# Normalising in the fourth slot and the low part in the fifth behind a block's own

## The chip, the cores and the metric

The kernel runs on one core of one Trainium2 chip. The metric is the device time of one execution in microseconds (us). Before the change it is 1390.27 us, the median of 3 runs (1390.03 to 1390.48). The engines are called by their short names: PE (TensorE), DVE (VectorE), ACT (ScalarE), POOL (GpSimd) and SP (SyncE, which issues DMAs).

## The reference

```python
x = x + gnn(layernorm(x), edges, weights, W_self, W_neigh, bias)     # 3125 nodes, 256 features, 50000 edges
x = x + ffn(layernorm(x))

def ffn(h):                                                          # 30 times, one after the other
    h = h + 0.01 * tanh(h)
    h = h * sigmoid(h)
    h = (h - mean(h)) * rsqrt(var(h) + 1e-5) * ln_w + ln_b
    h = h @ W.T + b
```

The change concerns the 30 layers of `ffn` alone. The mean and the variance are taken over the 256 features of a node.

## The kernel before, in words

The first 600 us or so normalise x, gather the source rows of all edges, sum them by destination and form the rows that enter the layers. The rest is the layer part.

**Blocks.** The nodes are cut into 7 blocks (NG) of 448 columns. A block is held transposed: features on the 128 partitions, in two chunks, nodes along the free axis. 30 layers of 7 blocks make 210 blocks in sequence, numbered b. Block b of a layer is made from block b - 7.

**Slots.** Every engine runs through slots q = 0 to 216, each in its own program order, and the engines meet at semaphores. `ffn_slots` writes slots 0 to 7 one by one, then a loop of 14 slots a turn (14 turns), then slots 204 to 216. Slots 210 to 216 make the last rows. In slot q each engine works on several blocks, each some slots behind its own:

- PE (`slot`, L1014): the two chunks of the product of block q (`chunk`, L945, 12 matmuls at L953), then the column sums of block q - 2 (`column_sums`, L974, matmuls at L994), then the factors of block q - 3 are spread over the partitions by four transposes (`spread_factors`, L998, recorded at L825).
- ACT (`slot`, L525): two tanh of block q (L495), the silu of block q - 1 (L505), the squared means of block q - 2 (L523), the squares of block q - 1 (L515, L516 or L518).
- DVE (`slot`, L803): the sums of block q - 2 transposed (L778), u of block q (L763), block q - 3 normalised into hnT (L782), squares of block q - 1 added (L788, every second block), and the high part of block q - 3, the same product rounded to f16 in hiT (L793).
- POOL (`slot`, L421): in three slots of fourteen the two silu chunks of block q - 1 are added (`add_silu`, L402), so that PE has fewer column sums; then the factors of block q - 2: variance (L409), plus epsilon (L411), to the power -0.5 (L414); then the low part of block q - 4, hnT - hiT in f16 (`low_part`, L419). In seven slots near the two ends a bias is added to residual rows (L393).

**What sets the order.** `wait_block(eng, s, q, d)` (L277) makes an engine wait in slot q until a semaphore counts block q - d. The product of block q reads hiT and loT of block q - 7, and its first matmul waits for both (`s_hi`, `s_lo`, L950 and L951). hnT, hiT, loT and sT have seven buffers; rstep, the factors, has two, and so has psF, where they are spread. DVE multiplies from psF. In the trace, loT appears as `gath`, hiT as `iota_f`, hnT as `work`, sT as `numT`, uT and sqT as `gath`, since they lie in those tensors.

Of the kernel before, what the change touches and what calls it, by code (L numbers as in the profile page):

```python
# [31 lines left out]
ALU = mybir.AluOpType  # L32
# [4 lines left out]
def gnn_ffn_kernel(nc, x, src, dst, edge_weight, w_self, w_neigh, gnn_bias, ln_w, ln_b, w_ffn, b_ffn, out):  # L37
# [11 lines left out]
    GT = 4  # L49
    NG = NT // GT  # L50
# [22 lines left out]
    with ExitStack() as ctx:  # L73
        def sb(name, shape, dt=F32):
            return ctx.enter_context(nc.sbuf_tensor(name, shape, dt))
# [58 lines left out]
        pair = sb("pair", [128, B])  # L134
        mean2 = sb("mean2", [128, 2, GT])
        vstep = sb("vstep", [128, 2, GT])
        rstep = sb("rstep", [128, 2, GT])
        lnb_mat = sb("lnb_mat", [128, KC, P])
        st = sb("st", [P, NT, 6])
        mv = sb("mv", [P, NT, 2])  # L140
# [7 lines left out]
        mhalf = sb("mhalf", [128, GT])  # L148
# [8 lines left out]
        psF = ps[:, 4:6, :]  # L157
# [69 lines left out]
        s_rs = sem("rstd_ready")  # L227
# [45 lines left out]
        def lagged(q, d):  # L273

            return not isinstance(q, int) or 0 <= q - d < K_LAST

        def wait_block(eng, s, q, d):  # L277

            if not isinstance(q, int) or q - d >= 0:
                eng.wait_ge(s, q - d + 1 if isinstance(q, int) else q + (1 - d))  # L280
# [64 lines left out]
        @block.gpsimd  # L345
        def _(pool):
            nc.gpsimd.memset(ident[:], 0.0).then_inc(s_pool, 1)
            pool.wait_ge(s_pool, 1)
            nc.gpsimd.affine_select(out=ident[:], in_=ident[:], compare_op=ALU.not_equal, fill=1.0, base=0,
                                    pattern=[[-1, 128]], channel_multiplier=1).then_inc(s_ident, 1)  # L350
            nc.gpsimd.memset(neighT[:, :, C:C + 1], 1.0 / (SHIFT * C)).then_inc(s_cst, 1)
            nc.gpsimd.iota(iota_f[:], pattern=[[1, SPAN]], base=0, channel_multiplier=0,
                           allow_small_or_imprecise_dtypes=True).then_inc(s_cst, 1)
            nc.gpsimd.memset(mhalf[:], -0.5).then_inc(s_cst, 1)
            nc.gpsimd.memset(eps4[:], LN_EPS).then_inc(s_eps, 1)

            pool.wait_ge(s_cst, 3)
            for g in range(NG):
                rows = rows_of(g)
                pool.wait_ge(s_var, g + 1)  # L360
                nc.gpsimd.tensor_tensor(rstd[:, rows], var[:, rows], mhalf[0:P, :], ALU.pow).then_inc(s_rec0, 1)
                pool.wait_ge(s_rec0, 2 * g + 1)
                nc.gpsimd.tensor_tensor(sd[:, rows], mv[:, rows, 0], rstd[:, rows], ALU.mult).then_inc(s_rec0, 1)
                pool.wait_ge(s_rec0, 2 * g + 2)
                nc.gpsimd.tensor_scalar(shift[:, rows], sd[:, rows], -1.0, SHIFT, ALU.mult, ALU.add).then_inc(s_rec, 1)

            pool.wait_ge(s_ln1w, 16 * NG)
            with pool.Fori(0, BODIES) as i:
                for seg in range(SEGS):

                    pool.wait_ge(s_idx, i * SEGS + (seg + 1))
                    pool.sem_inc(s_go, 1)
                    for r in range(seg * SEG, (seg + 1) * SEG):
                        nc.gpsimd.indirect_dma_start(  # L374
                            out=gath[:, r, :], out_offset=None, in_=ln1_dram[:, :],
                            in_offset=bass.IndirectOffsetOnAxis(ap=idx[:, r:r + 1], axis=0)).then_inc(s_g[r], 16)


            def layer_step(g):
                if g < NG:  # L380
                    pool.wait_ge(s_ss, (g + 1) * GT)
                    nc.gpsimd.tensor_scalar(ssq[:, rows_of(g)], ssq[:, rows_of(g)], EPS_NORM ** 2, None, ALU.max).then_inc(s_pool, 1)
                    pool.wait_ge(s_pool, g + 2)
                    nc.gpsimd.tensor_tensor(norm[:, rows_of(g)], ssq[:, rows_of(g)], mhalf[0:P, :], ALU.pow).then_inc(s_norm, 1)
                if 1 <= g <= NG:
                    n = g - 1
                    pool.wait_ge(s_var, NG + n + 1)
                    nc.gpsimd.tensor_tensor(rstd[:, rows_of(n)], var[:, rows_of(n)], mhalf[0:P, :], ALU.pow).then_inc(s_rstd1, 1)


            def bias_residual(g):
                pool.wait_ge(s_first, g + 1)
                nc.gpsimd.tensor_tensor(x_sb[:, rows_of(g), :], x_sb[:, rows_of(g), :],  # L393
                                        bff_bc[:, :].unsqueeze(1).broadcast_to([P, GT, C]), ALU.add).then_inc(s_xb, 1)

            def add_silu(q, i):

                if adds_silu(i - 1):
                    for c in range(KC):
                        wait_block(pool, s_silu[c], q, 1)  # L400
                    wait_block(pool, s_sum2, q, 4)
                    nc.gpsimd.tensor_tensor(pair[:, :], sT[:, (i - 1) % NG, 0, :], sT[:, (i - 1) % NG, 1, :], ALU.add).then_inc(s_sp, 1)  # L402
                else:
                    pool.sem_inc(s_sp, 1)

            def rstd_of(q, b, r):
                wait_block(pool, s_sumT, q, b)
                wait_block(pool, s_m2, q, b)
                nc.gpsimd.tensor_tensor(vstep[:, r, :], stats_of(r, 16), mean2[:, r, :], ALU.subtract).then_inc(s_v, 1)  # L409
                wait_block(pool, s_v, q, b)  # L410
                nc.gpsimd.tensor_tensor(vstep[:, r, :], vstep[:, r, :], eps4[:, :], ALU.add).then_inc(s_ve, 1)  # L411
                wait_block(pool, s_ve, q, b)
                wait_block(pool, s_fac, q, b + 2)
                nc.gpsimd.tensor_tensor(rstep[:, r, :], vstep[:, r, :], mhalf[:, :], ALU.pow).then_inc(s_rs, 1)  # L414

            def low_part(q, b, g):
                wait_block(pool, s_hn, q, b)
                wait_block(pool, s_hi, q, b)
                nc.gpsimd.tensor_tensor(loT[:, g, :, :], hnT[:, g, :, :], hiT[:, g, :, :], ALU.subtract).then_inc(s_lo, 1)  # L419

            def slot(q, i):  # L421
                if isinstance(q, int) and q in BIAS_AT:
                    bias_residual(BIAS_AT.index(q))
                if lagged(q, 1):
                    add_silu(q, i)
                if lagged(q, 2):
                    rstd_of(q, 2, (i - 2) % 2)
                if lagged(q, 4):
                    low_part(q, 4, (i - 4) % NG)

            pool.wait_ge(s_cst, 3)
            ffn_slots(slot, pool, layer_step)

        @block.scalar
# [105 lines left out]
        def _(dve):  # L540
# [239 lines left out]
            def normalize(q, b, r, g):  # L780
                wait_block(dve, s_fac, q, b)
                nc.vector.tensor_tensor(strips(hnT[:, g, :, :]), strips(sT[:, g, :, :]), factors(r), ALU.mult).then_inc(s_hn, 1)  # L782
# [9 lines left out]
            def high_part(q, b, r, g):  # L792
                nc.vector.tensor_tensor(strips(hiT[:, g, :, :]), strips(sT[:, g, :, :]), factors(r), ALU.mult).then_inc(s_hi, 1)  # L793
# [9 lines left out]
            def slot(q, i):  # L803
                if isinstance(q, int) and q == 0:
                    nc.vector.memset(psS, 0.0).then_inc(s_sums0, 1)
                if lagged(q, 2):
                    sums_to_columns(q, 2, (i - 2) % 2)
                if lagged(q, 0):
                    sum_u(q, i)
                else:  # L810
                    result(q - K_LAST, 0)
                    result(q - K_LAST, 1)
                if lagged(q, 3):
                    normalize(q, 3, (i - 3) % 2, (i - 3) % NG)
                if lagged(q, 1):
                    add_squares(q, i)
                if lagged(q, 3):
                    high_part(q, 3, (i - 3) % 2, (i - 3) % NG)

            ffn_slots(slot, dve, layer_step)  # L820

# [1 line left out]
        def _(pe):  # L823
            def transpose(o, i, n):
                return nc.tensor.transpose(o, i, ident[0:n, 0:n])  # L825
# [169 lines left out]
                                              start=(n == 0), stop=(n == len(parts) - 1), tile_position=(0, 32 * j))  # L995
                mm.then_inc(s_sum2, 1)

            def spread_factors(q, b, r):  # L998

                wait_block(pe, s_rs, q, b)  # L1000
                wait_block(pe, s_hi, q, b + 2)
                for n in range(GT):
                    mm = transpose(psF[:, r, n * 128:(n + 1) * 128], rstep[:, r, n:n + 1].broadcast_to([128, 128]), 128)
                mm.then_inc(s_fac, 1)

            def main(q, i, d):
# [7 lines left out]
            def slot(q, i):  # L1014
                main(q, i, 0)
                main(q, i, 1)
                if lagged(q, 2):
                    column_sums(q, i, 2, (i - 2) % 2, (i - 2) % NG)
                if lagged(q, 3):
                    spread_factors(q, 3, (i - 3) % 2)  # L1020

            pe.wait_ge(s_w16, 2)
            ffn_slots(slot, pe)
# [23 lines left out]
```

## Time and profile before

| | us |
|---|---|
| median of 3 runs | 1390.27 |
| profiled execution | 1389.26 |
| its span | 1387.4 |
| PE busy | 1201.6 (87%) |
| POOL busy | 1150.7 (83%) |
| DVE busy | 1009.2 (73%) |
| ACT busy | 774.3 (56%) |

The span runs from the first to the last instruction of one profiled execution. Busy times are sums over a whole span with a gather part (POOL and PE slowly fed) and a layer part (all four engines nearly full). The stretch that matters here is therefore the layer part alone, from about 598 us on. A matmul record lasts until its result has drained, so records overlap, and the distance of two starts says more than a duration.

### The profile page before, as it was taken

Reading aid. Unit: us, or ns where it says so; the run is one execution under the profiler, and the core shown is the slowest. Engines: PE = TensorE matmul, PEld = TensorE weight load, DVE = VectorE, ACT = ScalarE, POOL = GpSimd, SP = SyncE. Lnnn points to the kernel's source line nnn. Section 1 sums busy time; section 2 is a strip of 40 time slices with the busy share of each in tenths; the row PEclk is TensorE's granted clock in tenths of the full one; section 3 lists DMA queues with packets and bytes.
Section 4 is the critical chain, followed back from the end, with each engine's and each line's share of the span. In section 5 each row is a group of like instructions: output and inputs, shape, how many; then the busy total and the mean of one; then the engine's idle time right before and its main releaser. Section 6 shows DMA issues by size and latency. Waiting matters only on the chain.

```text
span 1387.4 us, 33310 instructions
## 1 busy us (share of the span) xinstructions
PE 1201.6 (87%) x10912; PEld 865.6 (62%) x10913; DVE 1009.2 (73%) x1937; ACT 774.3 (56%) x1533; POOL 1150.7 (83%) x1336
## 2 busy tenths in 40 slices
PE   0788787878788787589999999999999999999997
PEld 0777776777777677455555555555555555555556
DVE  8443333333333336789999999999999999999986
ACT  4100000000000003879989989989999999999982
POOL 4777777777777773599999999999999999999996
PEclk9655555555555559799999999999999999999999
DMA  8333333333333330000000000000000000000003
GB/s 242 105 107 107 104 106 107 104 106 107 105 106 107 104 106 12 1 2 2 0 0 0 0 0 0 0 0 0 0 0 0 0 0 0 0 0 0 0 1 94
DMA packets 24244, 63.64 MB, mean 46 GB/s; under 512 B 7561, under 2 KB 9268, under 8 KB 24150
## 3 DMA queue, kind: packets, MB, share of 16 engines
q0 software_dynamic: 18816, 51.41, 12.9%
q1 hardware_dynamic: 4894, 10.72, 2.6%
q10 hardware_dynamic: 442, 0.65, 0.2%
q14 instruction: 78, 0.64, 0.2%
q8 instruction: 14, 0.23, 0.1%
HBM read 56.33 MB, written 6.41 MB: 45 GB/s over the span
## 4 chain that ended last, share of the span: by engine, by line
PE 48%; POOL 25%; issue 14%; ACT 5%; DVE 4%; DMA 1%; DVEq 1%; POOLq 1%; ACTq 0%
PE ps L953 26%; POOL gath L374 19%; PE ps L825 8%; PE ps L994 7%; PE ps L880 5%; ACT numT L505 4%; POOL rstep L414 3%; PE ps L894 1%; PE ps L969 1%; DMA x_sb<-in_x_dram 1%; DVE y_sb L723 1%; POOL vstep L411 1%; DVE x_sb L730 1%; POOL vstep L409 1%; DMA gath<-ln_scratch,idx 1%
## 5 line engine op out<-in xcount | busy, mean ns | idle before, releaser
L374 POOL DMA_INDIRECT gath<-ln_scratch,idx x392 | 371.9, 949 | 125.9 <-issue 120.1
L880 PE MATMUL ps<-onehot,gath 128*128 128x64 f32 x1568 | 338.3, 401 | 94.6 <-DVE onehot L663 64.0
L880 PEld LDWEIGHTS ps<-onehot,gath 128*128 128x128 f32 x1568 | 329.0, 313 | 114.2 <-DVE onehot L663 76.5
L419 POOL TENSOR_TENSOR gath<-work,iota_f 128x896 f16<-128x896 f32 x210 | 398.3, 1897 | 0.7 <-DVE iota_f L793 0.7
L953 PE MATMUL ps<-iota_f,w 128*128 128x448 f16 x1624 | 374.3, 353 | 0.0
L495 ACT ACTIVATE gath<-ps,bcol 128x448 f32<-128x448 f32 x406 | 254.8, 628 | 78.2 <-PE ps L953 77.9
L470 ACT COPY lnT<-ps 128x224 f32<-128x224 f32 x28 | 9.7, 346 | 455.8 <-PE ps L825 455.8
L505 ACT ACTIVATE numT<-gath,bcol 128x448 f32<-128x448 f32 x406 | 246.7, 657 | 0.0
L953 PEld LDWEIGHTS ps<-iota_f,w 128*128 128x128 f16 x1624 | 159.1, 98 | 114.0 <-issue 0.7
L782 DVE TENSOR_TENSOR work<-numT,ps 128x896 f32<-128x896 f32 x210 | 225.0, 1072 | 6.1 <-PE ps L825 6.1
L414 POOL TENSOR_TENSOR rstep<-vstep,mhalf 128x4 f32<-128x4 f32 x210 | 212.3, 1011 | 17.5 <-POOL vstep L411 2.2
L793 DVE TENSOR_TENSOR iota_f<-numT,ps 128x896 f16<-128x896 f32 x210 | 225.3, 1073 | 0.0
L763 DVE TENSOR_TENSOR gath<-ps,gath 128x896 f32<-128x896 f32 x210 | 221.1, 1053 | 2.8 <-ACT gath L495 2.8
L953 PE MATMUL ps<-gath,w 128*128 128x448 f16 x812 | 220.1, 353 | 0.0
L669 DVE TENSOR_TENSOR numT<-numT,ps 128x128 f32 x196 | 56.4, 288 | 179.5 <-PE ps L880 179.3
L663 DVE TENSOR_SCALAR onehot<-iota_f,dstT,wT 128x64 f32<-128x64 f32 x394 | 107.9, 332 | 91.1 <-issue 81.5
L825 PE MATMUL ps<-ident,rstep 128*128 128x128 f32 x840 | 137.4, 286 | 28.8 <-POOL rstep L414 28.8
L825 PEld LDWEIGHTS ps<-ident,rstep 128*128 128x128 f32 x840 | 86.7, 137 | 68.1 <-POOL rstep L414 37.0
L953 PEld LDWEIGHTS ps<-gath,w 128*128 128x128 f16 x812 | 79.6, 98 | 74.4 <-issue 0.4
L994 PE MATMUL ps<-numT,ones_c 128*32 128x112 f32 x2640 | 98.4, 267 | 7.4 <-ACT gath L516 3.8
L994 PE MATMUL ps<-gath,ones_c 128*32 128x112 f32 x2520 | 100.6, 262 | 1.1 <-ACT gath L518 0.7
L778 DVE STREAM_TRANSPOSE stats<-ps 128x128 f32<-128x128 f32 x210 | 65.4, 312 | 48.8 <-PE ps L994 43.5
(124 smaller groups left out, 1098.7 us busy)
## 6 DMA issues: line engine op xcount, KB each, us to landing
gath<-ln_scratch,idx POOLq DMA_INDIRECT x392, 2.7
ln_scratch<-work SPq DMA_DIRECT2D x7, 448.0 KB, 6.3
x_sb<-in_x_dram SPq DMA_DIRECT2D x7, 384.0 KB, 7.8
out_dram<-x_sb SPq DMA_DIRECT2D x7, 384.0 KB
x_sb<-in_x_dram ACTq DMA_DIRECT2D x7, 60.0 KB, 8.0
out_dram<-x_sb SPq DMA_DIRECT2D x7, 60.0 KB
w_raw<-in_L_gnn_W_self_dram SPq DMA_DIRECT2D x1, 256.0 KB, 11.5
w_raw<-in_L_gnn_W_neigh_dram SPq DMA_DIRECT2D x1, 256.0 KB, 11.7
```

The lines of the kernel that those rows point to most:

```text
L374: nc.gpsimd.indirect_dma_start(out=gath[:, r, :], out_offset=None, in_=ln1_dram[:, :], in_offset=bass.IndirectOffsetOnAxis(ap=idx[:, r:r + ...
L414: nc.gpsimd.tensor_tensor(rstep[:, r, :], vstep[:, r, :], mhalf[:, :], ALU.pow).then_inc(s_rs, 1)
L419: nc.gpsimd.tensor_tensor(loT[:, g, :, :], hnT[:, g, :, :], hiT[:, g, :, :], ALU.subtract).then_inc(s_lo, 1)
L495: nc.scalar.activation(uT[:, i % 2, c, :], psZ[:, (i % 2) * KC + c, 0:B], ACT.Tanh, bias=zero_col[:, 0:1] if first else bcol[:, c:c + 1], ...
L505: nc.scalar.activation(sT[:, (i - 1) % NG, c, :], uT[:, (i - 1) % 2, c, :], ACT.Silu, bias=zero_col[:, 0:1] if first else bcol[:, c:c + 1] ...
L763: nc.vector.tensor_tensor(uT[:, i % 2, :, :], psZ[:, (i % 2) * KC:(i % 2 + 1) * KC, 0:B], uT[:, i % 2, :, :], ALU.add).then_inc(s_u, 1)
L782: nc.vector.tensor_tensor(strips(hnT[:, g, :, :]), strips(sT[:, g, :, :]), factors(r), ALU.mult).then_inc(s_hn, 1)
L793: nc.vector.tensor_tensor(strips(hiT[:, g, :, :]), strips(sT[:, g, :, :]), factors(r), ALU.mult).then_inc(s_hi, 1)
L825: return nc.tensor.transpose(o, i, ident[0:n, 0:n])
L880: mm = nc.tensor.matmul(psB[:, j % 2, c * W:(c + 1) * W], rows, onehot[:, j % 2, h, :], start=(h == 0), stop=(h == 1))
L953: mm = nc.tensor.matmul(psZ[:, (i % 2) * KC + d, 0:B], w16[:, wp, c, d * 128:(d + 1) * 128], (loT if part else hiT)[:, g, c, :], start=(n ...
L994: mm = nc.tensor.matmul(o, ones_c[:, row, :], nodes[:, j, :, :], start=(n == 0), stop=(n == len(parts) - 1), tile_position=(0, 32 * j))
```

## The change

The factors of block b are spread in slot b + 4 (before b + 3), normalising and the high part follow in slot b + 4 (before b + 3), and the low part in slot b + 5 (before b + 4). rstep gets seven buffers (NG), and POOL's wait ahead of L414 is for the spreading of block b - 6 (before b - 2).

```diff
-        rstep = sb("rstep", [128, 2, GT])
+        rstep = sb("rstep", [128, NG, GT])
...
-            def rstd_of(q, b, r):
+            def rstd_of(q, b, r, g):
...
-                wait_block(pool, s_fac, q, b + 2)
-                nc.gpsimd.tensor_tensor(rstep[:, r, :], vstep[:, r, :], mhalf[:, :], ALU.pow).then_inc(s_rs, 1)
+                wait_block(pool, s_fac, q, b + NG - 1)
+                nc.gpsimd.tensor_tensor(rstep[:, g, :], vstep[:, r, :], mhalf[:, :], ALU.pow).then_inc(s_rs, 1)
...
-                    rstd_of(q, 2, (i - 2) % 2)
-                if lagged(q, 4):
-                    low_part(q, 4, (i - 4) % NG)
+                    rstd_of(q, 2, (i - 2) % 2, (i - 2) % NG)
+                if lagged(q, 5):
+                    low_part(q, 5, (i - 5) % NG)
...
-                if lagged(q, 3):
-                    normalize(q, 3, (i - 3) % 2, (i - 3) % NG)
+                if lagged(q, 4):
+                    normalize(q, 4, (i - 4) % 2, (i - 4) % NG)
                 if lagged(q, 1):
                     add_squares(q, i)
-                if lagged(q, 3):
-                    high_part(q, 3, (i - 3) % 2, (i - 3) % NG)
+                if lagged(q, 4):
+                    high_part(q, 4, (i - 4) % 2, (i - 4) % NG)
...
-            def spread_factors(q, b, r):
+            def spread_factors(q, b, r, g):
...
-                    mm = transpose(psF[:, r, n * 128:(n + 1) * 128], rstep[:, r, n:n + 1].broadcast_to([128, 128]), 128)
+                    mm = transpose(psF[:, r, n * 128:(n + 1) * 128], rstep[:, g, n:n + 1].broadcast_to([128, 128]), 128)
...
-                if lagged(q, 3):
-                    spread_factors(q, 3, (i - 3) % 2)
+                if lagged(q, 4):
+                    spread_factors(q, 4, (i - 4) % 2, (i - 4) % NG)
```

Inside the loop each engine keeps its order of operations within a slot; what changes is the block that an operation works on. The order below shows what moves visibly. On POOL, in the slots just ahead of the loop and in its first slots (L393 is the bias on residual rows, L419 the low part, L280 a register instruction that works out a count to wait for):

```order
@@ -83,5 +83,4 @@
 L411 TENSOR_TENSOR vstep<-vstep,eps4 128x4
 L414 TENSOR_TENSOR rstep<-vstep,mhalf 128x4
-L419 TENSOR_TENSOR gath<-work,iota_f 128x896
 L393 TENSOR_TENSOR x_sb<-x_sb,bff_bc 112x1024
 L409 TENSOR_TENSOR vstep<-stats,mean2 128x4
```

The first low part comes one slot later. In the first slots of the loop, the rows of the kernel after are:

```order
 L409 TENSOR_TENSOR vstep<-stats,mean2 128x4
 L411 TENSOR_TENSOR vstep<-vstep,eps4 128x4
 L280 REGISTER_ALU
 L414 TENSOR_TENSOR rstep<-vstep,mhalf 128x4
 L280 REGISTER_ALU
 L419 TENSOR_TENSOR gath<-work,iota_f 128x896
```

and of the kernel before, for the same slot:

```order
 L409 TENSOR_TENSOR vstep<-stats,mean2 128x4
 L411 TENSOR_TENSOR vstep<-vstep,eps4 128x4
 L414 TENSOR_TENSOR rstep<-vstep,mhalf 128x4
 L419 TENSOR_TENSOR gath<-work,iota_f 128x896
```

A register instruction stands ahead of L414 in three slots of a turn (before in one) and ahead of L419 in two (before in none). On PE the last spreading moves behind a further group of last rows (L969), near the end of the program:

```order
@@ -375,4 +374,5 @@
 L969 MATMUL ps<-w16,iota_f 112x256 x4
 L969 MATMUL ps<-w16,gath 112x256 x2
+L825 MATMUL ps<-ident,rstep 128x128 x4
 L969 MATMUL ps<-w16,iota_f 112x256 x4
 L969 MATMUL ps<-w16,gath 112x256 x2
```

The factors of the last block are spread one slot later there.

## Rows read from the trace of the kernel before

**Rows 1.** Busy time by stretch: stretch, length, engines, granted clock, DMA share, GB/s.

```profile
597.73:1335.95 738.22, 720.31 (x8377) 426.36 (x8376) 696.52 (x889) 666.21 (x1284) 689.95 (x835) 1.00 0.00 0
1335.95:1359.38 23.43, 18.39 (x211) 10.78 (x210) 18.77 (x25) 18.06 (x36) 22.46 (x25) 1.00 0.01 2
1359.38:1387.40 28.02, 21.90 (x239) 20.88 (x237) 18.24 (x26) 3.34 (x7) 17.17 (x16) 1.00 0.40 116
```

**Rows 2.** Waits (total, times, longest), then timeline: start, us, instruction, idle before.

```profile
PE ps L825 <- POOL rstep L414: 24.2, 46, 2.1
...
907.67 0.65 PE L825 MATMUL ps<-ident,rstep 128*128 128x128 f32 x4 [0.37 <-POOL rstep L414]
...
909.44 0.20 POOL L409 TENSOR_TENSOR vstep<-stats,mean 128x4 f32<-128x4 f32 x1
...
912.82 0.20 POOL L409 TENSOR_TENSOR vstep<-stats,mean 128x4 f32<-128x4 f32 x1
...
924.68 0.20 POOL L411 TENSOR_TENSOR vstep<-vstep,eps 128x4 f32<-128x4 f32 x1
925.04 1.01 POOL L414 TENSOR_TENSOR rstep<-vstep,mhalf 128x4 f32<-128x4 f32 x1 [0.16 <-POOL vstep L411]
...
959.82 0.65 PE L825 MATMUL ps<-ident,rstep 128*128 128x128 f32 x4 [0.38 <-POOL rstep L414]
```

**Rows 3.** Timeline of a slot without a pair addition, 1001 to 1009 us.

```profile
1001.01 0.59 PEld L953 LDWEIGHTS ps<-iota_f,w 128*128 128x128 f16 x4
...
1003.59 0.63 ACT L495 ACTIVATE gath<-ps,bcol 128x448 f32<-128x448 f32 x1 [0.26 <-PE ps L953]
...
1004.13 1.21 ACT L505 ACTIVATE numT<-gath,bcol 128x448 f32<-128x448 f32 x2
...
1004.77 0.58 PEld L953 LDWEIGHTS ps<-iota_f,w 128*128 128x128 f16 x4
1004.88 0.92 PE L953 MATMUL ps<-iota_f,w 128*128 128x448 f16 x4
1005.25 0.19 ACT L523 ACTIVATE mean<-stats 128x4 f32<-128x4 f32 x1
...
1005.58 0.20 POOL L409 TENSOR_TENSOR vstep<-stats,mean 128x4 f32<-128x4 f32 x1
...
1005.86 0.20 POOL L411 TENSOR_TENSOR vstep<-vstep,eps 128x4 f32<-128x4 f32 x1
...
1006.14 1.01 POOL L414 TENSOR_TENSOR rstep<-vstep,mhalf 128x4 f32<-128x4 f32 x1
...
1007.11 1.90 POOL L419 TENSOR_TENSOR gath<-work,iota_f 128x896 f16<-128x896 f32 x1
...
1007.27 1.07 DVE L793 TENSOR_TENSOR iota_f<-numT,ps 128x896 f16<-128x896 f32 x1
...
1008.33 0.58 PEld L953 LDWEIGHTS ps<-iota_f,w 128*128 128x128 f16 x4
```

**Rows 4.** Timeline of the next slot, with a pair addition, 1007 to 1012 us.

```profile
1007.88 1.22 ACT L505 ACTIVATE numT<-gath,bcol 128x448 f32<-128x448 f32 x2
...
1009.23 1.14 POOL L402 TENSOR_TENSOR pair<-numT 128x448 f32<-128x448 f32 x1 [0.21 <-issue]
...
1010.32 0.20 POOL L409 TENSOR_TENSOR vstep<-stats,mean 128x4 f32<-128x4 f32 x1
...
1010.88 1.02 POOL L414 TENSOR_TENSOR rstep<-vstep,mhalf 128x4 f32<-128x4 f32 x1
...
1011.88 1.90 POOL L419 TENSOR_TENSOR gath<-work,iota_f 128x896 f16<-128x896 f32 x1
...
1011.95 0.13 PEld L825 LDWEIGHTS ps<-ident,rstep 128*128 128x128 f32 x1 [0.61 <-POOL rstep L414]
1011.96 0.32 PE L825 MATMUL ps<-ident,rstep 128*128 128x128 f32 x1 [0.37 <-POOL rstep L414]
```

**Rows 5.** Timeline near the end, a bias addition and the wait behind it.

```profile
1341.45 2.37 POOL L393 TENSOR_TENSOR x_sb<-x_sb,bff_bc 112x1024 f32<-112x1024 f32 x1
...
1345.40 0.65 PE L825 MATMUL ps<-ident,rstep 128*128 128x128 f32 x4 [2.09 <-POOL rstep L414]
```

**Rows 6.** Busy time by stretch, just ahead of the layers.

```profile
540.00:560.00 20.00, 13.71 (x58) 12.43 (x58) 19.58 (x76) 12.93 (x45) 8.38 (x11) 1.00 0.00 0
560.00:580.00 20.00, 9.10 (x65) 7.43 (x64) 15.77 (x53) 15.43 (x36) 8.07 (x8) 0.64 0.00 1
```

## The prediction, made before the changed kernel ran

> **What bounds the kernel now.** I read the stretches first, then the chain of waits and the waits, then one stretch of the timeline instruction by instruction. [rows 1] cut the span into what the change touches: 738.22 us of layer loop (597.73 to 1335.95), in which PE is busy 720.31 us, POOL 689.95 us, DVE 696.52 us and ACT 666.21 us at a granted clock of 1.00, then 23.43 us with the last bias additions, then 28.02 us of last rows. Nothing before block 0 of the layers is touched.
>
> The loop repeats every 14 slots. Two spread transposes (L825) of the same place in that pattern begin at 907.67 and 959.82 [rows 2], so a round takes 52.15 us, 3.73 us a slot. PE's own work in it: weight loads of the first chunk begin at 1001.01, 1004.77 and 1008.33 [rows 3], so a slot whose column sums take 32 records of L994 (16 matmuls) is 3.76 us and one with 24 records is 3.56 us. A round has four of the long ones (i - 2 in 1, 5, 9, 13) and ten short: 4 x 3.76 + 10 x 3.56 = 50.64 us. The missing 1.51 us a round is the wait in front of L825 for POOL's L414, 24.2 us in 46 waits [rows 2]. Those waits stand behind POOL's pair additions (L402, 1.14 us), three to a round. POOL without a wait needs 3.38 us a slot (909.44 to 912.82 [rows 2]) and 1.09 us more with a pair (1009.23 to 1010.32 [rows 4]), so 14 x 3.38 + 3 x 1.09 = 50.6 us a round. PE and POOL are nearly level, and between them the path has little play.
>
> **The change, part by part.**
>
> 1. Spreading block b a slot later (slot b + 4). The 210 x 4 transposes are the same number at the same place in PE's slot, so no work is added. The wait for L414 gets a whole slot of slack, more than the 0.37 us left over at 1011.96 [rows 4]. Gain at most 1.51 us a round.
>
> 2. Seven buffers of factors. POOL's L414 for block b now waits for the spreading of block b - 6; PE did that before POOL gets there. In three places of a round the count needs a register instruction ahead of L414 and in two ahead of L419, against one before. L411 and L414 begin 0.28 us apart (1005.86, 1006.14 [rows 3]), but 0.36 us where the register instruction stands today (924.68, 925.04 [rows 2]). So 0.08 us for each of the four added ones; half of them are in even slots, which will turn out to be the path: 0.16 us a round, between 0 (they hide in a wait) and 4 x 0.28 = 1.1 us (each as dear as a small instruction).
>
> 3. Normalising and high part (L782, L793) in slot b + 4, behind the spreading of the same slot as before. DVE's order in a slot is unchanged, 0 us. PE needs the high part in slot b + 7. High parts end 1.07 us behind 1007.27 [rows 3], during the following PE slot, two slots early. ACT's silu over sT waits for the high part of eight blocks back; also early. The new places cost nothing by themselves.
>
> 4. The low part (L419) in slot b + 5. This one has no room. PE's chunk of slot q waits, ahead of its first matmul, for the low part of block q - 7. POOL makes that one now in its slot q - 2, before in q - 3. And POOL's slot q - 2 can't begin before PE's slot q - 2 is over: L409 needs the column sums that end that slot, transposed, and their squared mean. So a loop closes over two slots: PE chunk, tanh, silu, squared mean, L409, L411, L414, L419, PE chunk two slots on.
>
> Its length, from the slot whose first weight load is at 1001.01 [rows 3]: second tanh at 1003.59, silu pair at 1004.13 (1.21 us), squared mean at 1005.25, L409 at 1005.58, L411 at 1005.86, L414 at 1006.14, L419 at 1007.11 for 1.90 us, end 1009.01. That is 8.00 us. The hand-over from POOL to PE is 0.06 us (L414 ends 1010.88 + 1.02 = 1011.90, PE starts at 1011.96 [rows 4]). Turn without a pair: 8.06 us. PE's own two slots are 3.76 + 3.56 = 7.32 us, and the row of 1008.33 shows PE there 0.68 us before that low part is done. Today nobody minds, since it is needed a slot later.
>
> With a pair, the slot of 1004.77: silu ends 1007.88 + 1.22 = 1009.10, L402 at 1009.23, L409 at 1010.32, L414 at 1010.88, L419 at 1011.88 for 1.90 us, end 1013.78 [rows 4]. That is 9.01 us, with the hand-over 9.07 us.
>
> Even slots and odd slots are two separate loops. The pair additions fall in POOL's slots with i = 4, 8, 12, all even, so the even loop carries all three: 4 x 8.06 + 3 x 9.07 = 59.45 us a round. The odd one needs 7 x 8.06 = 56.42 us and fits between. With the register instructions 59.6 us, against 52.15 us: 7.45 us a round lost, the gain of part 1 already gone in it. I expect PE to stand still some 0.74 us in front of each even chunk without and 1.75 us with a pair behind it. The waiting instruction is the first matmul of L953, and column sums, spreading and with them ACT, DVE and POOL stand behind it.
>
> What these waits could be instead: at least 0, if the loop had play that the timeline hides, and at most both loops at 9.07 us a turn. A chunk that starts on an idle array could be faster than in the flow: its first matmul begins 0.11 us behind its first load (1004.77, 1004.88 [rows 3]). By that much I let the turn shrink for the low end: 7 x 0.11 = 0.8 us a round.
>
> The Trainium skill (TensorE: Matmul & The Clock Gate, first table) says that the queue of the tensor engine pulls weight loads ahead of matmuls that are in flight. If it also did so past this wait, the load's 0.11 us would leave each turn and the sum would be 11 us lower. The row at 1011.95 [rows 4] has the load begin with the matmul, both behind the wait, so I don't take it.
>
> 5. Head and tail. Low parts begin one slot later in the head, which takes 1.9 us of POOL work out before slot 7 and puts the wait for low part 0 in its place: 0. In the tail three of the 2.37 us additions (L393) sit in POOL's slots; today PE waits behind them at the spreading, 2.09 us in one case, and would then wait at the chunk [rows 5]. The last rows lose some 1.3 us by their low parts, and the slots before win as much less. I take +1 us, between -3 and +5.
>
> **Sum.** The wait for a low part stands in slots 7 to 209 with full chunks, 203 slots or 14.5 rounds. 14.5 x 7.45 = 108.0 us, with the tail 109 us. The profiled execution took 1389.26 us (span 1387.4), so 1498.3 us; the median of the runs shown is 1.0 us above it: 1499 us.
>
> **Rivals.**
>
> *No loop, only the gain.* No engine gets more work; if buffers of seven blocks hide the later low part, the waits at L825 go and PE runs at 50.64 us a round: 14.5 x -1.51 = -22 us, 1368 us. It decides if low parts end before PE's slot: they would have to come 0.68 us earlier in the plain and 1.4 us earlier in the pair case. For it speaks that POOL has 48 us idle in the loop [rows 1]; against it the row of 1007.11, which is late with POOL not waiting on itself. I give it 0.04.
>
> The Trainium skill (Perfetto Trace Analysis, section Identifying the Most-Contended Engine) finds the bottleneck by occupancy. By that rule this rival would win, as the change leaves the busy time of POOL and PE as it is. [Rows 3] show a chain of dependencies as long as the throughput bound, so I weigh it low.
>
> *Both loops pay for the pairs.* If POOL, late on the even slot, also holds up the odd one, every turn is 9.07 us: 63.5 us a round, 14.5 x 11.3 = +164 us, 1555 us. Against it: after a pair, POOL's next slot is free at 9.01 us of the even loop and the odd one asks at 3.56 + 4.57 = 8.13 us, which leaves the odd low part 0.9 us late, in a loop with 59.45 - 56.42 = 3.0 us of play. Chance 0.04.
>
> *The clock falls.* PE would be busy 50.64 of 59.6 us, 85%. At 540 to 560 us it was busy 13.71 of 20 us and was granted 1.00; at 560 to 580 us 9.10 of 20 us and 0.64, a mean of stretches at 2.4 and at 1.2 GHz [rows 6]. At 1.2 GHz throughout, PE's round would double to 101.3 us: +713 us, 2103 us. 85% is nearer to the first row; 0.02.
>
> **Chances and range.** The forecast has 0.89, with its own range from 1484 us (-11 by the faster start, -3 tail) to 1516 us (+14 for the register instructions at their dearest, +4 tail). Another 0.01 is a low part whose gain and loss cancel. No change can be told from this kernel's measurement within 0.2%, 2.8 us. Faster 0.04, same 0.01, slower 0.95. The rivals hold 0.11 in all, so the range needs to reach none of them: 1482 to 1516 us.
>
> **What would show it.** Right: a wait of PE L953 for POOL L419 that the trace of before doesn't have, some 100 to 110 times and 120 to 130 us in total, in even slots only; the waits at L825 for L414 gone outside the tail; a round of 59 to 60 us; POOL busy about 82% in the loop, with L409 waiting for the squared mean in most slots; clock 1.00. Wrong in its main step: no wait in front of L953, a round near 50.6 us. Wrong in the size: waits in odd slots too, or turns of other lengths than 8.06 and 9.07 us.

## The result and the profile after

The changed kernel takes 1505.45 us, the median of 5 runs (1503.99 to 1507.78), against 1390.32 us for the kernel before (5 runs, 1390.03 to 1390.5). The ratio is 1.0826 with a 95% interval of 1.0813 to 1.084: slower by 115 us. The forecast was 1499 us, in a range of 1482 to 1516 us. The profiled execution took 1503.99 us (span 1502.1), 114.7 us more than the one of before.

The page of the kernel after, parts 1 and 4, the lines that answer to the small table of before:

```profile
span 1502.1 us, 33334 instructions
PE 1227.6 (82%) x10912; PEld 862.7 (57%) x10913; DVE 1014.8 (68%) x1937; ACT 780.2 (52%) x1533; POOL 1151.7 (77%) x1336
...
POOL 37%; issue 25%; PE 23%; ACT 8%; DVE 4%; DMA 1%; POOLq 1%; ACTq 1%; DVEq 0%
```

No engine has more instructions of work, and POOL's busy time is the same to 1 us (1150.7 before). PE's grew by 26 us (1201.6 before) without an added matmul; why is told below, under the rule on occupancy. All engines are busy for a smaller share: most of the time went into waits. The chain that ended last is now 37% POOL and 23% PE.

Its stretches of busy time, with the columns of [rows 1]: the loop, then 700 us of its middle.

```profile
597.73:1450.00 852.27, 745.19 (x8400) 424.30 (x8404) 703.95 (x892) 675.05 (x1289) 693.19 (x839) 0.99 0.00 0
...
620.00:1320.00 700.00, 610.75 (x6896) 348.19 (x6896) 580.98 (x736) 556.13 (x1063) 570.48 (x690) 0.99 0.00 0
```

PE was busy 720.31 of 738.22 us in [rows 1]; now it is 610.75 of 700 us, 87%, and POOL 81%. The granted clock is 0.99, not 1.00; that comes back below.

The waits of the kernel after between 620 and 1470 us (who waited, for whom: us in total, times, longest):

```profile
...
DVE stats L778 <- PE ps L994: 146.7, 195, 4.2
PE ps L953 <- POOL gath L419: 109.4, 100, 2.0
PEld ps L953 <- DVE gath L763: 84.0, 42, 2.1
...
POOL vstep L409 <- ACT mean L523: 72.6, 56, 2.9
PEld ps L953 <- issue: 57.1, 106, 2.2
POOL pair L402 <- ACT numT L505: 40.3, 41, 1.0
```

The row of L953 for L419 did not exist before: PE's chunk waits for the low part 100 times, 109.4 us. 98 of these waits stand in even slots; the two others, at 1458.50 and 1468.09 us, lie behind the loop. The wait of L825 for L414, 24.2 us in [rows 2], has no row any more. The row of PEld for L763 belongs to the same standing still, seen from the weight loads: it is put down to DVE, though L763 had been done for 0.94 us in the case shown below (1012.68 + 1.05 = 1013.73, against 1014.67). The chunk waits for several semaphores, and the profile names one. DVE, ACT and POOL wait further down the same chain; none of them is the cause.

One turn of the loop, timeline of the kernel after:

```profile
1001.17 0.51 PEld L953 LDWEIGHTS ps<-iota_f,w 128*128 128x128 f16 x4
1001.20 0.92 PE L953 MATMUL ps<-iota_f,w 128*128 128x448 f16 x4
...
1003.56 0.59 PE L994 MATMUL ps<-numT,ones_c 128*32 128x112 f32 x16
...
1003.62 1.90 POOL L419 TENSOR_TENSOR gath<-work,iota_f 128x896 f16<-128x896 f32 x1
...
1005.32 0.20 ACT L523 ACTIVATE mean<-stats 128x4 f32<-128x4 f32 x1
...
1005.63 0.51 PEld L953 LDWEIGHTS ps<-iota_f,w 128*128 128x128 f16 x4 [0.76 <-issue]
1005.66 0.20 POOL L409 TENSOR_TENSOR vstep<-stats,mean 128x4 f32<-128x4 f32 x1
1005.66 0.92 PE L953 MATMUL ps<-iota_f,w 128*128 128x448 f16 x4 [0.55 <-POOL gath L419]
...
1007.19 1.90 POOL L419 TENSOR_TENSOR gath<-work,iota_f 128x896 f16<-128x896 f32 x1
...
1009.20 0.51 PEld L953 LDWEIGHTS ps<-iota_f,w 128*128 128x128 f16 x4
...
1010.02 1.14 POOL L402 TENSOR_TENSOR pair<-numT 128x448 f32<-128x448 f32 x1 [0.93 <-ACT numT L505]
...
1012.66 1.89 POOL L419 TENSOR_TENSOR gath<-work,iota_f 128x896 f16<-128x896 f32 x1
1012.68 1.05 DVE L763 TENSOR_TENSOR gath<-ps,gath 128x896 f32<-128x896 f32 x1
...
1014.67 0.51 PEld L953 LDWEIGHTS ps<-iota_f,w 128*128 128x128 f16 x4 [1.95 <-DVE gath L763]
1014.70 0.92 PE L953 MATMUL ps<-iota_f,w 128*128 128x448 f16 x4 [1.74 <-POOL gath L419]
```

The slot of 1001.17 is an odd one and has no wait in front; the one of 1005.66 starts 0.14 us behind the end of the low part at 1003.62 + 1.90 = 1005.52; the odd slot of 1009.20 is 8.03 us behind the one of 1001.17. In the slot of 1005.66 POOL has a pair addition, and the chunk two slots on starts at 1014.70, 9.04 us later, having waited 1.74 us.

From start to start of L419 over 14 slots a round takes 59.43 us where it is undisturbed (59.42 to 59.45), and 52.14 us before. The turns of the even slots in one such round are 8.10, 9.04, 8.02, 8.03, 9.03, 8.02 and 9.20 us: three long ones for three pair additions.

### The profile page after: what moved, and what is told of

Its sections match the earlier page's. It is cut to its first block, busy times and chain, and to the rows that moved or that the text cites. A ratio compares the mean times of both kernels' runs of the same rounds, so it can differ in the third digit from the quotient of the medians.

```text
span 1502.1 us, 33334 instructions
## 1 busy us (share of the span) xinstructions
PE 1227.6 (82%) x10912; PEld 862.7 (57%) x10913; DVE 1014.8 (68%) x1937; ACT 780.2 (52%) x1533; POOL 1151.7 (77%) x1336
## 4 chain that ended last, share of the span: by engine, by line
POOL 37%; issue 25%; PE 23%; ACT 8%; DVE 4%; DMA 1%; POOLq 1%; ACTq 1%; DVEq 0%
POOL gath L374 19%; PE ps L953 17%; POOL gath L419 13%; ACT numT L505 7%; PE ps L880 3%; POOL vstep L411 1%; POOL vstep L409 1%; PE ps L969 1%; DMA x_sb<-in_x_dram 1%; PE ps L894 1%; DVE y_sb L723 1%; DVE x_sb L730 1%; PE ps L928 1%; POOLq L280 1%; PE ps L825 1%
## 5 line engine op out<-in xcount | busy, mean ns | idle before, releaser
L953 PE MATMUL ps<-iota_f,w 128*128 128x448 f16 x1624 | 381.4, 358 | 114.1 <-POOL gath L419 114.1
L419 POOL TENSOR_TENSOR gath<-work,iota_f 128x896 f16<-128x896 f32 x210 | 397.4, 1893 | 2.2 <-DVE iota_f L793 2.2
L953 PEld LDWEIGHTS ps<-iota_f,w 128*128 128x128 f16 x1624 | 150.6, 98 | 254.6 <-DVE gath L763 85.4
L414 POOL TENSOR_TENSOR rstep<-vstep,mhalf 128x4 f32<-128x4 f32 x210 | 212.0, 1009 | 19.9 <-POOL vstep L411 6.8
L953 PE MATMUL ps<-gath,w 128*128 128x448 f16 x812 | 224.1, 358 | 0.0
L763 DVE TENSOR_TENSOR gath<-ps,gath 128x896 f32<-128x896 f32 x210 | 221.5, 1055 | 3.0 <-ACT gath L495 2.8
L825 PE MATMUL ps<-ident,rstep 128*128 128x128 f32 x840 | 136.8, 286 | 0.0
L953 PEld LDWEIGHTS ps<-gath,w 128*128 128x128 f16 x812 | 80.6, 99 | 77.4 <-issue 5.4
L409 POOL TENSOR_TENSOR vstep<-stats,mean 128x4 f32<-128x4 f32 x210 | 41.3, 197 | 89.2 <-ACT mean L523 82.4
L825 PEld LDWEIGHTS ps<-ident,rstep 128*128 128x128 f32 x840 | 86.5, 136 | 35.8 <-issue 35.5
```

The lines of the kernel that those rows point to most:

```text
L414: nc.gpsimd.tensor_tensor(rstep[:, g, :], vstep[:, r, :], mhalf[:, :], ALU.pow).then_inc(s_rs, 1)
L763: nc.vector.tensor_tensor(uT[:, i % 2, :, :], psZ[:, (i % 2) * KC:(i % 2 + 1) * KC, 0:B], uT[:, i % 2, :, :], ALU.add).then_inc(s_u, 1)
L953: mm = nc.tensor.matmul(psZ[:, (i % 2) * KC + d, 0:B], w16[:, wp, c, d * 128:(d + 1) * 128], (loT if part else hiT)[:, g, c, :], start=(n ...
```

## The experiments

Each kernel was run beside the kernel before on the same chip, and its ratio is to that one, which took 1390.71 us beside the first four, 1391.47 us beside the next four and 1392.69 us beside the last two. Times are medians. Where a round of 14 slots is given, it is read from start to start of L419 in the undisturbed part of the loop.

### Which part of the change costs

**The low part alone**, in the kernel before:

```diff
-                if lagged(q, 4):
-                    low_part(q, 4, (i - 4) % NG)
+                if lagged(q, 5):
+                    low_part(q, 5, (i - 5) % NG)
```

> The kernel before, with the low part (L419) alone moved from slot b + 4 to b + 5; spreading, normalising, high part and the two factor buffers as before. If the loop over two slots (PE chunk, ACT, POOL factors, low part, PE chunk) is the whole loss, the round of 14 slots is 59.4 us as in the kernel after, and the time about 1496 us plus 1.7 us for each stretch of lower clock, 1496 to 1508 us, with the waits at L825 for L414 still there in pair slots. Rival: the later normalising or the later spreading has a share; then this kernel lies clearly below the kernel after, the nearer to 1390 us the larger that share.

Measured: 1501.02 us, ratio 1.0801 (1.0776 to 1.0825), round 59.28 us. Its waits between 620 and 1350 us:

```profile
PE ps L953 <- POOL gath L419: 74.0, 86, 1.3
...
PE ps L825 <- POOL rstep L414: 15.3, 37, 0.5
```

One line of the change makes the loss. The kernel after is 4 us slower still, and the intervals of the two ratios overlap; some 2 of these 4 us are 14.5 rounds of 59.43 in place of 59.28 us, told below under the register instructions. The waits at L825 are still there, but they lie in the shadow of the loop: what PE waits there, it needn't wait at the next L953, whose longest wait is 1.3 us here and 1.9 us in the kernel after, between 620 and 1350 us.

**The low part put back**, in the kernel after; spreading, normalising and high part stay in slot b + 4:

```diff
-                if lagged(q, 5):
-                    low_part(q, 5, (i - 5) % NG)
+                if lagged(q, 4):
+                    low_part(q, 4, (i - 4) % NG)
```

> The kernel after, with the low part (L419) put back into slot b + 4, now right behind the high part of the same slot. The loop over two slots is gone, the factors keep their slack. By the loop theory the time falls back to the level of before: the waits of L953 for L419 vanish, the round is 51.8 us by the level of PE (50.64 us) and POOL (50.6 us) and the pair's wait at the column sums, 1385 us, between 1368 us (PE alone) and 1400 us (POOL then waits for the high part in every slot and falls behind). Rival: the later spreading and normalising cost by themselves; then it stays above 1440 us.

Measured: 1384.2 us, ratio 0.995 (0.9934 to 0.9967), round 51.87 us. The later spreading and normalising cost nothing that shows; the round is 0.27 us shorter than before, where part 1 of the prediction allowed at most 1.51 us.

**The low part ahead of the factors**, still in slot b + 5:

```diff
             def slot(q, i):
...
+                if lagged(q, 5):
+                    low_part(q, 5, (i - 5) % NG)
                 if lagged(q, 1):
                     add_silu(q, i)
                 if lagged(q, 2):
                     rstd_of(q, 2, (i - 2) % 2, (i - 2) % NG)
-                if lagged(q, 5):
-                    low_part(q, 5, (i - 5) % NG)
```

> The kernel after, low part still in slot b + 5, but ahead of the pair addition and of the factors in POOL's slot. The low part then no longer follows the squared mean of the same slot, so no loop over two slots closes. Loop theory: round about 51.8 us, 1386 us (1370 to 1400). Rival, that slot b + 5 is too late however it is ordered: L953 goes on waiting for L419 and the time stays above 1450 us.

Measured: 1382.41 us, ratio 0.9938 (0.9922 to 0.9955), round 51.79 us. This tells the lateness of the slot from the loop: the slot number is that of the kernel after, only the order within POOL's slot differs, and the loss is gone. Its waits between 620 and 1350 us (columns as above):

```profile
PEld ps L994 <- POOL pair L402: 17.2, 42, 0.5
...
PE ps L953 <- POOL gath L419: 2.9, 2, 1.6
```

The low part no longer follows the squared mean of its slot, so only 2 waits are left at L953. What PE waits for now are pair additions, 42 times at the column sums.

**Seven factor buffers alone**, in the kernel before:

```diff
-        rstep = sb("rstep", [128, 2, GT])
+        rstep = sb("rstep", [128, NG, GT])
...
-                wait_block(pool, s_fac, q, b + 2)
-                nc.gpsimd.tensor_tensor(rstep[:, r, :], vstep[:, r, :], mhalf[:, :], ALU.pow).then_inc(s_rs, 1)
+                wait_block(pool, s_fac, q, b + NG - 1)
+                nc.gpsimd.tensor_tensor(rstep[:, g, :], vstep[:, r, :], mhalf[:, :], ALU.pow).then_inc(s_rs, 1)
```

> The kernel before with seven factor buffers and POOL's wait on the spreading of block b - 6, nothing moved. The two buffers never made POOL wait, so no gain; the register instructions cost at most 0.16 us a round on the path: 1390 to 1393 us. Rival: a share of the loss is this part's; then more than 1395 us.

Measured: 1392.65 us, ratio 1.0005 (0.9995 to 1.0014), round 52.20 us against 52.14 us. No change that can be told in the time. The 0.06 us a round are what the added register instructions cost where no loop over two slots stands; in the kernel after they cost more, as told below.

### What sets the length of a turn

**No pair additions**, in the kernel after (`adds_silu`):

```diff
-            return i % UNROLL in (3, 7, 11)
+            return False
```

> The kernel after without any pair addition (L402): PE adds both silu chunks itself in every slot. Each even turn is then the plain one, 8.03 us, a round 7 x 8.03 = 56.2 us (after: 59.43 us measured), although PE gets 3 x 0.2 us a round more work. So 14.5 x 3.2 = 46 us less than the kernel after: 1459 us, 1450 to 1465 us. Rival, the pair is not on the path (the loop costs the same without it): 1505 us or, by PE's added work, some us more.

Measured: 1449.78 us, ratio 1.0417 (1.0399 to 1.0434), round 56.36 us, seven turns of 8.03 to 8.11 us. The round is 0.16 us off, for two turns of 8.10 and 8.11 us in which a register instruction stands ahead of L414. The time is 9 us below the expected 1459 us and just under its range. The two profiled executions differ by 53.3 us (1503.99 against 1450.72): the round gives 14.5 x 3.07 = 44.5 us of it, and the clock, told below, 8.3 us.

**Pairs in both parities**, in the kernel after:

```diff
-            return i % UNROLL in (3, 7, 11)
+            return i % UNROLL in (3, 8, 11)
```

> The kernel after with the three pair additions of a round at i = 3, 8, 11 in place of 3, 7, 11, so that two fall in POOL's even slots and one in an odd slot. If even and odd slots are two loops and the slower paces, the even loop needs 5 x 8.03 + 2 x 9.04 = 58.2 us, with the handing over between the loops at most 58.8 us: 0.6 to 1.2 us a round less than 59.43 us, 9 to 18 us less, about 1492 us. Rival, there is one loop and each pair costs what it costs wherever it stands: the same time as the kernel after, 1505 us.

Measured: 1487.4 us, ratio 1.0698 (1.068 to 1.0716), round 58.66 us. Moving one pair addition by one slot takes 0.77 us from each round, 14.5 x 0.77 = 11 us, with PE and POOL doing the same kind and number of additions. A single loop would have kept 59.43 us. That the round is 58.66 and not 58.2 us fits the hand-over between the loops that the expectation allowed for: the first chunks of odd slots, which in the kernel after never wait for L419 between 620 and 1400 us, now do so 27 times in that stretch, up to 1.14 us. The profiled execution is 16.9 us faster than that of the kernel after; the 6 us beyond the rounds go with the clock, which falls in one round of the loop here and in five there.

**Filler into the wait**, in the kernel after; in odd slots three of the four transposes of the spreading are done twice:

```diff
-            def spread_factors(q, b, r, g):
+            def spread_factors(q, b, r, g, q_odd=False):
...
-                for n in range(GT):
+                for n in (*range(3 if q_odd else 0), *range(GT)):
...
-                    spread_factors(q, 4, (i - 4) % 2, (i - 4) % NG)
+                    spread_factors(q, 4, (i - 4) % 2, (i - 4) % NG, i % 2 == 1)
```

> The kernel after with three more transposes in front of the spreading of every odd slot (the first three of its four, done twice), directly ahead of the even chunk that waits; 0.44 us of PE work into a wait of 0.55 us or more. If the six stretches of 1.2 GHz in the layer part of the kernel after come from PE's standing still, they vanish or grow fewer, the waits for L419 shrink by 0.44 us each and the undisturbed round stays 59.4 us: 1496 us, 1494 to 1502 us, with less scatter. Rival, the stretches have nothing to do with PE's activity: as many as in the kernel after, and 1503 to 1512 us.

Measured: 1496.6 us, ratio 1.0761 (1.0743 to 1.0779), 9 us faster than the kernel after with more work on PE. The added transposes fill 0.33 us of each wait (not the 0.44 us that was expected):

```profile
1000.94 0.98 PE L825 MATMUL ps<-ident,rstep 128*128 128x128 f32 x7
1002.13 0.92 PE L953 MATMUL ps<-iota_f,w 128*128 128x448 f16 x4 [0.22 <-POOL gath L419]
```

Four transposes take 0.65 us and seven 0.98 us, and the wait of an even chunk without a pair is 0.22 us in place of 0.55 us. All rounds of its loop take 59.4 to 59.5 us; in the kernel after, five of the 13 behind the first take 61.0 to 61.1 us. Between 620 and 1320 us this is its stretch:

```profile
620.00:1320.00 700.00, 637.15 (x7224) 376.98 (x7224) 586.42 (x743) 561.41 (x1074) 576.63 (x696) 1.00 0.00 0
```

The granted clock is 1.00 throughout, where the kernel after has 0.99 with 610.75 us of PE busy. One place of the kernel after shows what 0.99 hides, first the granted clock around it, then PE's timeline:

```profile
845.00:848.40 3.40, 3.40 (x40) 1.86 (x38) 3.12 (x5) 3.15 (x7) 2.55 (x5) 1.00 0.00 0
848.40:851.80 3.40, 1.50 (x6) 0.68 (x6) 3.40 (x5) 1.68 (x5) 3.16 (x5) 0.84 0.00 0
851.80:855.20 3.40, 3.40 (x33) 1.53 (x32) 0.13 (x1) 1.31 (x3) 1.87 (x2) 0.66 0.00 0
855.20:858.60 3.40, 3.40 (x44) 2.11 (x48) 3.29 (x4) 3.14 (x6) 1.86 (x4) 1.00 0.00 0
```

```profile
850.37 1.37 PE L953 MATMUL ps<-iota_f,w 128*128 128x448 f16 x4 [1.90 <-POOL gath L419]
851.52 0.95 PE L953 MATMUL ps<-gath,w 128*128 128x448 f16 x2
852.27 1.70 PE L953 MATMUL ps<-iota_f,w 128*128 128x448 f16 x4
853.76 0.72 PE L953 MATMUL ps<-gath,w 128*128 128x448 f16 x2
854.41 0.59 PE L994 MATMUL ps<-numT,ones_c 128*32 128x112 f32 x16
```

Behind a wait of 1.90 us, at a pair addition, PE's clock falls to the 1.2 GHz level for part of one slot. The chunk takes 4.04 us from 850.37 to the column sums at 854.41, against 2.36 us for the same instructions at the 2.4 GHz level (1001.20 to 1003.56 in the turn shown first). That is 1.7 us, and this chunk is on the path. All five falls inside the loop stand behind such a wait at a pair addition, of 1.74 to 1.91 us. The length of that single wait does not decide it: in the first experiment the clock also fell in five of the 13 rounds, with no wait at L953 above 1.3 us (though each with one of up to 0.5 us at L825 shortly before), and with the filler, where waits of up to 1.6 us are left, in none.

### Whether a version beats both kernels

**Low part first and no pairs**, the kernel after with two edits:

```diff
-            return i % UNROLL in (3, 7, 11)
+            return False
...
+                if lagged(q, 5):
+                    low_part(q, 5, (i - 5) % NG)
                 if lagged(q, 1):
                     add_silu(q, i)
                 if lagged(q, 2):
                     rstd_of(q, 2, (i - 2) % 2, (i - 2) % NG)
-                if lagged(q, 5):
-                    low_part(q, 5, (i - 5) % NG)
```

> The kernel with the low part first in POOL's slot, and no pair addition. No loop, POOL's round 14 x 3.38 = 47.3 us, so PE alone paces: 14 slots, seven with 12 and seven with 16 matmuls of column sums, 7 x 3.56 + 7 x 3.76 = 51.24 us, against 51.79 us with the pairs: 8 us less, 1375 us, faster than both kernels. Rival, PE's longer column sums cost more than the pair's waits: above 1382 us.

Measured: 1372.46 us, ratio 0.9858 (0.9841 to 0.9874), round 51.23 us as worked out from PE's slots.

```profile
620.00:1320.00 700.00, 700.00 (x8416) 419.58 (x8416) 670.36 (x862) 640.94 (x1245) 620.03 (x766) 1.00 0.00 0
```

That is the stretch of 620 to 1320 us: PE has no gap left in it, POOL has 80 us. In the order with pairs it was 693.06 us for PE and 656.48 us for POOL.

**The kernel before without pairs**, nothing moved:

```diff
-            return i % UNROLL in (3, 7, 11)
+            return False
```

> The kernel before without any pair addition, nothing moved. If POOL's pair additions are all that makes PE wait at the spreading, PE alone paces here too: 51.24 us a round as in the kernel with the low part first and no pairs, 1377 us, 4 us above that one by the three bias additions near the end, behind which the spreading still waits. Rival, the slack that the later spreading gives is needed even without pairs: rounds of 51.5 us or more, 1381 us and up.

Measured: 1374.71 us, ratio 0.9876 (0.9852 to 0.99), round 51.23 us. So nearly all of the gain comes from leaving out the pair additions, without any move.

**Low part back in slot b + 4 and no pairs**, the kernel after with:

```diff
-            return i % UNROLL in (3, 7, 11)
+            return False
...
-                if lagged(q, 5):
-                    low_part(q, 5, (i - 5) % NG)
+                if lagged(q, 4):
+                    low_part(q, 4, (i - 4) % NG)
```

> The kernel with spreading, normalising and high part in slot b + 4, the low part in the same slot b + 4, and no pair addition. PE alone paces, 51.24 us a round, about 1372 us like the one with the low part first. Rival, the low part that waits for the high part of its own slot holds up POOL: L414 then comes late and rounds are above 51.3 us.

Measured: 1372.26 us, ratio 0.9858 (0.9841 to 0.9874), round 51.23 us. The low part does wait for the high part of its slot, up to 0.5 us in 96 slots, and nobody waits for it. The two reordered versions are level. The 2 us by which they are faster than the one that only leaves the pairs out lie within the intervals.

## Why the forecast held, and where it missed

**The main step** (part 4, a loop over two slots) is what the trace and the runs show. Forecast turns of 8.06 and 9.07 us, measured 8.02 to 8.10 and 9.03 to 9.20 us; forecast round 59.6 us, measured 59.43 us. The first experiment puts the loss on that edit, the third shows that it is the order behind the squared mean and not the slot number that does it, the fifth that the pair additions lengthen the turns, the sixth that even and odd slots are two loops. Waits of L953 were forecast 100 to 110 times and 120 to 130 us, in even slots only. There are 100, 98 of them in even slots, and 109.4 us, below the forecast. Part of that is how a wait is counted: the record of the last transpose runs 0.16 us past the place where an unhindered chunk begins (4 transposes last 0.65 us, the next chunk begins 0.49 us behind their start, 855.12 and 855.61), and the wait is counted from its end. With 100 x 0.16 us it would be 125 us.

The turn without a pair came out to 0.03 us partly by luck. The hand-over from POOL to PE was taken at 0.06 us and is 0.14 us (1005.52 to 1005.66); the first matmul was taken to begin 0.11 us behind its load and begins 0.03 us behind it (1005.63 and 1005.66). The two nearly cancel.

**The gain of the spreading** (part 1) was already inside. It is real but small: 52.14 to 51.87 us a round in the second experiment, 0.27 of at most 1.51 us. Taken in full, as the first rival does, it was too hopeful: with PE at 50.64 and POOL at 50.6 us a round, the next thing that is late is the pair addition at the column sums. The rival without a loop, 1368 us, would thus have been wrong even if the loop hadn't been there: the second and third experiments come to 1384.2 and 1382.41 us.

**Register instructions** (part 2) were taken at 0.16 us a round, and that is what they cost in this loop: 59.43 us against 59.28 us in the first experiment, which has the two buffers. The place is the same even slot, first in the kernel after, then in the first experiment:

```profile
1028.53 0.20 POOL L411 TENSOR_TENSOR vstep<-vstep,eps 128x4 f32<-128x4 f32 x1
1028.89 1.02 POOL L414 TENSOR_TENSOR rstep<-vstep,mhalf 128x4 f32<-128x4 f32 x1 [0.16 <-POOL vstep L411]
...
1027.67 0.20 POOL L411 TENSOR_TENSOR vstep<-vstep,eps 128x4 f32<-128x4 f32 x1
1027.95 1.02 POOL L414 TENSOR_TENSOR rstep<-vstep,mhalf 128x4 f32<-128x4 f32 x1
```

The distance is 0.36 and 0.28 us, in two even slots of a round; these are the turns of 8.10 and 9.20 us (8.03 and 9.11 us in the first experiment). The way there was not quite the forecast one: both stand ahead of L414, and the two ahead of L419 cost nothing, as L419 begins 0.98 us behind L414 with and without them. The 0.06 us of the fourth experiment are for a kernel in which POOL's chain is not the path all the time.

**The clock** is the step that missed. The forecast was 1.00 throughout, with a cost of nothing, and the fall only as a rival at one level for the whole loop. The kernel after falls to 1.2 GHz for a short stretch in five of the 13 rounds behind the first, at a cost of 1.6 to 1.7 us each, 8.3 us in the profiled execution. It was passed over by comparing PE's mean of 85% with means of 20 us stretches, and a fall in one slot of fourteen doesn't show in such a comparison. The filler experiment takes the stretches away and 9 us with them.

**The sum** then reads: loop 14.5 x (59.43 - 52.14) = 105.7 us in place of 108.0 us, clock 8.3 us in place of 0, head and tail 0.7 us in place of 1 us: 114.7 us, the difference of the two profiled executions. The 0.7 us are what is left over and were not measured by themselves; one more fall of the clock, at 1458 us, lies in them. Forecast were 109 us. The loop was taken 2.3 us too dear and the clock left out.

**What was to be seen.** L409 was expected to wait for the squared mean in most slots; it has such a wait in 56 of some 200, and in 41 slots with a pair the pair addition waits for the silu in its place. Of the 14 slots of a round, four even ones without a pair wait 1.0 to 1.2 us for it, more where the clock fell, and are listed. In four odd ones L409 begins 0.14 us behind the end of the squared mean, and POOL's own low part ends at about the same time (both at 1005.52 in the turn shown), so that no wait is listed; in the slots with a pair and the odd ones behind them it comes from POOL's own work. So the squared mean has a part in 8 slots of 14. POOL's share, 82% forecast, is 81%.

**The rule on occupancy** of the Trainium skill (Perfetto Trace Analysis, Identifying the Most-Contended Engine) pointed to no loss, as no engine gets more work; here the measurement decides against it, 1505.45 us. PE's busy time did grow, from 1201.6 to 1227.6 us, but by the waits themselves. By an estimate from the rows, some 16 us of it are the 0.16 us of the last record that lie bare at each of the 100 waits, and 8 us are the matmuls at the 1.2 GHz level. For the last kernels, where PE fills 700 of 700 us, the trace agrees with the rule again.

The Trainium skill (TensorE: Matmul & The Clock Gate, first table) says that weight loads are pulled ahead of matmuls that are in flight. Past the wait for the low part no row shows it: the load begins at 1005.63, 0.11 us behind the low part's end at 1005.52.

## What to carry to other kernels

Moving a step later in a software pipeline is free only until its result meets the engine that feeds it: follow the result around, count the slots that the circle spans, and add up the durations of the instructions on it; if the sum is above that many slots of the busiest engine, the circle sets the pace. The order of the steps within one engine's slot decides whether such a circle closes, as much as the slot number does. Work that was moved to another engine to relieve the busiest one has to be weighed again when both are level: here the three pair additions save PE 0.6 us a round (51.23 to 50.64 us) and cost 1.5 us in waits (50.64 to 52.14 us).

## What was not expected of the hardware

Waits of under 2 us, one in every second slot, went with a PE clock that fell to 1.2 GHz now and then: with waits up to 1.9 us behind the pair additions it fell in five of 13 rounds, and with the low part alone moved, waits up to 1.3 us, in five as well. With one pair moved into an odd slot it fell in one, without pairs, with waits at L953 of 0.6 us at most, in none, and with the filler, with waits up to 1.6 us, in none either. Adding 0.33 us of useless transposes to every second slot made the kernel 9 us faster. What it is about a given round that makes the clock fall in it and not in the next, equal one stays open.
